# Projections and second attention of a four-part transformer kernel: first weights, constants and operands loaded and split one stage earlier; a column group's weights split by step 12 of 16

### Which function is being tuned?

```python
x = x + tanh(g_xattn[0]) * L0_xattn(layernorm(x), ctx_2048, ...)   # attention 1
x = x + tanh(g_ffn[0])   * L0_ffn(layernorm(x), ...)               # experts
x = x + tanh(g_xattn[1]) * L1_xattn(layernorm(x), ctx_2048, ...)   # attention 2
x = x + tanh(g_ffn[1])   * L1_ffn(layernorm(x), ...)

# inside L1_xattn: 4 x 512 tokens, 512 channels, 8 groups of 2 heads of 128
ln_out = _ln(hidden_states, ln_w, ln_b)
q  = _ln(_fp8_linear_pertensor(ln_out, wq,  wq_scale,  q_in_scale),  qln_w,  qln_b)    # 2048 columns
qx = _ln(_fp8_linear_pertensor(ln_out, wqx, wqx_scale, qx_in_scale), qxln_w, qxln_b)   # 2048 columns
k  = _ln(_fp8_linear_pertensor(ln_out, wk,  wk_scale,  k_in_scale),  kln_w,  kln_b)    # 1024 columns
v  =     _fp8_linear_pertensor(ln_out, wv,  wv_scale,  v_in_scale)                     # 1024 columns
kx, vx = split(cond @ w_kv_x.T)        # kx normalised too
core, xout = _gqa(q, k, v), _gqa(qx, kx, vx)
# _div_clamp_fp8(x, s): clip(x / s), to bfloat16, to float8 and back
```

### Which lines change?

- In `l1_projections`, the scaling, centring, rounding and subtraction of the next group's slice k go to steps 3k, 3k+1, 3k+2 and 3k+3 (4k, 4k+1, 4k+2, 4k+3 before). The raw weights are asked for at step 11 of two groups earlier (step 0 of one group earlier before).
- The raw weights of group 0 are loaded in step 3 of `combine_norm`, into a buffer that the two stages share. The constants by kind are loaded and worked out in the experts stage, into buffers that stay.
- `combine_norm` no longer waits at its end for its stores of xq, the keys and the values; the projections wait for them ahead of the loads that need them. TensorE's first tile waits for the low parts one depth slice at a time. ScalarE scales slice k+1 of group 0 ahead of rounding slice k.
- In the last column group (v), SyncE loads the attention's operands of groups 0 and 1 at steps 3 and 5, and ScalarE and GpSimd split those of group 0 at steps 8 to 15. The attention starts without them to make.
- The attention's inverse of `smooth` moves from the start of VectorE's work into its sequence.
- A `Mem` without semaphores of its own no longer ends with a clearing and a barrier.

The core of the diff:

```diff
@@ combine_norm, sync
+                if r == 3:
+                    sp.wait_ge(w_centred, 2 * KT)
+                    sp.dma_start(Wr[:], wT[:, :, 0:CG]).then_inc(carry.w_in, 16)
...
-            for h in range(2):
-                sp.wait_ge(v_stored[h], 16 * NT)
-                sp.wait_ge(k_stored[h], 16 * NT)
-                sp.wait_ge(xq_stored[h], 16 * CHUNKS // 2)
@@ l1_projections, sync
-            w_load(0)
-            sp.dma_start(ins[:], ...)
-            sp.dma_start(ws[:], ...)
-            sp.dma_start(lnw[:], ...)
-            sp.dma_start(lnb[:], ...)
             for r in range(NT):
+                for h in range(2):
+                    sp.wait_ge(carry.xq_stored[h], 16 * 2 * (r // 4 + 1))
                 x_load(0, r)
+            w_load(1)
+            for h in range(2):
+                sp.wait_ge(carry.vx_stored[h], 16 * NT)
+                sp.wait_ge(carry.kx_stored[h], 16 * NT)
...
-                if r == 0 and not last(i):
-                    w_load(i + 1)
+                if r == 11 and not (isinstance(i, int) and i >= NCG - 2):
+                    w_load(i + 2)
...
+            def next_operands(seg, i, r):
+                if last(i) and r in (3, 5):
+                    if r == 3:
+                        for h in range(2):
+                            sp.wait_ge(stored[h], 16 + 16 * sum(COUNTS[k] for k in NORM) // 2)
+                            sp.wait_ge(v_stored[h], 16 + 16 * NT // 2)
+                    load_group(sp, t, carry, (r - 3) // 2, (r - 3) // 2)
@@ l1_projections, tensor
-                if r == 0:
+                first = isinstance(i, int) and i == 0
+                if r == 0 and not first:
                     pe.wait_ge(w_lo.sem, w_lo.done(i))
...
                 for k in range(KT):
+                    if r == 0 and first:
+                        pe.wait_ge(w_lo.sem, w_lo.part(i, k))
@@ l1_projections, scalar
-                if r % 4 == 0:
-                    scale(i + 1, r // 4)
-                if r % 4 == 2:
-                    hi(i + 1, r // 4)
+                if r % 3 == 0 and r // 3 < KT:
+                    scale(i + 1, r // 3)
+                if r % 3 == 2 and r // 3 < KT:
+                    hi(i + 1, r // 3)
...
+            def next_hi(seg, i, r):
+                if last(i) and r >= NT // 2:
+                    k = r - NT // 2
+                    slot = OPERANDS[k]
+                    act.wait_ge(carry.raw_in[0], LOADS * 16)
+                    nc.scalar.copy(carry.hi[:, 0, slot], carry.raw[:, 0, slot]).then_inc(carry.op_hi.sem, 1)
...
-            act.wait_ge(consts, 9)
+            scale(0, 0)
             for k in range(KT):
-                scale(0, k)
+                if k + 1 < KT:
+                    scale(0, k + 1)
                 hi(0, k)
@@ l1_projections, vector
-                if r % 4 == 1 and not last(i):
-                    centre(i + 1, r // 4)
+                if r % 3 == 1 and r // 3 < KT and not last(i):
+                    centre(i + 1, r // 3)
@@ l1_projections, gpsimd
-                if r % 4 == 3 and not last(i):
-                    lo(i + 1, r // 4)
+                if r % 3 == 0 and 0 < r <= 3 * KT and not last(i):
+                    lo(i + 1, r // 3 - 1)
...
+            def next_lo(seg, i, r):
+                if last(i) and r >= NT // 2:
+                    k = r - NT // 2
+                    slot = OPERANDS[k]
+                    pool.wait_ge(carry.op_hi.sem, carry.op_hi.part(0, k))
+                    nc.gpsimd.tensor_tensor(carry.lo[:, 0, slot], carry.raw[:, 0, slot], carry.hi[:, 0, slot],
+                                            ALU.subtract).then_inc(carry.op_lo.sem, 1)
@@ l1_attention
-            load(0, 0)
-            load(1, 1)
...
-            act.wait_ge(c_done, 1)
-            for k, slot in enumerate(ORDER):
-                operand_hi(0, 0, slot, k)
...
-            for k, slot in enumerate(ORDER):
-                operand_lo(0, 0, slot, k)
@@ l0_experts
+            load_kind_constants(sp, g, t, k_in)      # sync, ahead of the loop over the lots
...
+            kind_constants(dve, v, g, k_in, k_done)  # vector, at the end
+def load_group(sp, t, carry, n, rb):
+    QT = S // P
+    tok, gr = n // G1 * S, n % G1
+    for br in range(BR1):
+        for base, slot, heads in ((br * H1, Q_ + br * HPG, HPG), (BR1 * H1 + br * G1, K_ + br, 1)):
+            row = (gr * heads + base) * DH1
+            sp.dma_start(carry.raw[:, rb, slot:slot + heads], t["lnT"][bass.ds(row, heads * DH1), bass.ds(tok, S)]
+                         .rearrange("(h p) t -> p h t", p=P)).then_inc(carry.raw_in[rb], 16)
+        sp.dma_start(carry.raw[:, rb, V_ + br].rearrange("p (k c) -> p k c", k=QT),
+                     t["v1"][br, bass.ds(tok, S), bass.ds(gr * DH1, DH1)]
+                     .rearrange("(k p) c -> p k c", p=P)).then_inc(carry.raw_in[rb], 16)
```

### Where does the old version spend its time?

The page is one execution under the profiler, slowest core; times in us unless marked ns, Lnnn a source line. Parts: engine busy times, 40 slices in busy tenths (PEclk is TensorE's granted clock), DMA queues, the critical chain, the costliest instruction groups (busy, mean ns, idle before and its releaser), DMA issues. The chain is left out here.

```text
span 3395.5 us, 57647 instructions
## 1 busy us (share of the span) xinstructions
PE 2967.9 (87%) x15511; PEld 2362.9 (70%) x15542; DVE 2407.9 (71%) x4803; ACT 2095.9 (62%) x4247; POOL 1345.9 (40%) x1667
## 2 busy tenths in 40 slices
PE   6859898687999969859999969999999999899677
PEld 4636665475888858647777758888888888687444
DVE  6759998764667568746666259899999899525387
ACT  3458887331666546536666468888888888422254
POOL 3400000513000066235555257777777777331122
PEclk9979999897999989979999989999999999899899
DMA  5776553405778478754546532322222232476200
GB/s 181 242 167 150 147 144 97 135 35 192 261 256 281 157 236 248 186 152 136 171 142 183 178 111 93 93 91 93 83 82 86 92 93 67 141 253 204 73 22 28
DMA packets 403247, 490.88 MB, mean 145 GB/s; under 512 B 36388, under 2 KB 251828, under 8 KB 403092
## 3 DMA queue, kind: packets, MB, share of 16 engines
q1 hardware_dynamic: 391140, 440.31, 43.1%
q0 software_dynamic: 11952, 48.78, 4.1%
HBM read 312.69 MB, written 176.31 MB: 144 GB/s over the span
## 5 line engine op out<-in xcount | busy, mean ns | idle before, releaser
L2810 POOL TENSOR_SCALAR h_probs<-h_exp,h_rowsum_inv 128x512 f32<-128x512 f32 x512 | 357.9, 699 | 271.8 <-PE h_pT L2660 258.7
L2736 DVE TENSOR_REDUCE h_neg_max<-h_scores 128x1 f32<-128x512 f32 x512 | 349.4, 682 | 110.5 <-PE h_scores L2652 110.3
L2702 ACT ACTIVATE h_exp<-h_scores,h_neg_max 128x512 f32<-128x512 f32 x512 | 355.8, 695 | 113.8 <-DVE h_neg_max L2736 104.6
L2797 POOL TENSOR_TENSOR h_lo<-h_raw,h_hi 128x512 fp32r<-128x512 f32 x256 | 330.3, 1291 | 48.6 <-ACT h_hi L2691 48.6
L2749 DVE TENSOR_TENSOR h_probsT_lo<-h_pT,h_probsT_hi 128x512 fp32r<-128x512 f32 x512 | 348.6, 681 | 0.0
L2390 PE MATMUL g_pQ<-g_w_hi,g_x 128*128 (+1 forms) x640 | 275.1, 430 | 61.4 <-POOL g_w_lo L2513 60.0
L2660 PE MATMUL h_pT<-ident,h_probs 128*128 128x128 f32 x2048 | 306.8, 272 | 0.9 <-POOL h_probs L2810 0.8
L2660 PEld LDWEIGHTS h_pT<-ident,h_probs 128*128 128x128 f32 x2048 | 255.2, 141 | 69.0 <-POOL h_probs L2810 2.0
L2711 ACT CAST h_probsT_hi<-h_pT 128x512 fp32r<-128x512 f32 x512 | 301.1, 588 | 0.9 <-PE h_pT L2660 0.9
L2390 PE MATMUL g_pQ<-g_w_lo,g_x 128*128 (+1 forms) x640 | 260.3, 407 | 0.0
L2673 PE MATMUL h_pO<-h_probsT_hi,h_hi 128*128 128x512 f32 x512 | 244.5, 477 | 0.0
(11 more groups left out here) (418 smaller groups left out, 8347.4 us busy)
## 6 DMA issues: line engine op xcount, KB each, us to landing
e_w_raw<-in_w SPq DMA_DIRECT2D x24, 1792.0 KB, 7.7
lnT<-g_out SPq DMA_DIRECT2D x160, 256.0 KB, 2.3
h_raw<-lnT SPq DMA_DIRECT2D x64, 512.0 KB, 5.2
e_w_raw<-in_w SPq DMA_DIRECT2D x24, 896.0 KB, 9.7
b_q_stack<-qk SPq DMA_DIRECT2D x64, 256.0 KB, 7.0
b_k_stack<-qk SPq DMA_DIRECT2D x64, 256.0 KB, 8.9
xq<-f_out SPq DMA_DIRECT2D x16, 1024.0 KB
g_x<-xq SPq DMA_DIRECT2D x64, 256.0 KB, 2.9
```

The costliest lines, as they stand in the source:

```text
L2702: nc.scalar.activation(Pr[:, r % 4], pS[r % 2][:], ACT.Exp, bias=nmax[:, r % 4:r % 4 + 1], accum_out=rsum[:, r % 4:r % 4 + 1]).then_inc(ex ...
L2736: v.tensor_reduce(nmax[:, r % 4:r % 4 + 1], pS[r % 2][:], axis=AX, op=ALU.max, negate=True).then_inc(nmax_done.sem, 1)
L2797: nc.gpsimd.tensor_tensor(Lo[:, gb, slot], Raw[:, gb, slot], Hi[:, gb, slot], ALU.subtract).then_inc(op_lo.sem, 1)
L2810: nc.gpsimd.tensor_scalar(Pn[:, r % 4], Pr[:, r % 4], rinv[:, r % 4:r % 4 + 1], 1.0, ALU.mult, ALU.mult).then_inc(norm_done.sem, 1)
```

### How long did it take before?

| | |
|---|---|
| median of 3 runs | 3400.31 us (3397.11 to 3408.0) |
| profiled execution, its own time | 3397.18 us |
| its span in the profile | 3395.5 us |
| TensorE matmul busy | 2967.9 us (87%) |
| TensorE weight load | 2362.9 us (70%) |
| VectorE | 2407.9 us (71%) |
| ScalarE | 2095.9 us (62%) |
| GpSimd | 1345.9 us (40%) |
| mean granted TensorE clock | 0.951 |

### What happened to the run time?

The kernel now needs 1.6% less time.

| | before | after |
|---|---|---|
| median | 3398.71 us | 3344.62 us (3335.5 to 3347.56) |
| ratio, with its 95% interval | | 0.9836 (0.9822 to 0.985) |
| span of the profiled execution | 3395.5 us | 3345.8 us |
| TensorE matmul busy | 2967.9 us | 2955.3 us |
| granted TensorE clock, mean | 0.951 | 0.956 |

What follows compares the result with a forecast made beforehand. TensorE was taken to set the pace in the projections, idle at group borders and both stage ends. Gains of 36, 15 and 17 us made 68, so 3400.3 - 68 = 3332 us, range 3316 to 3352.

Steps and rivals of the forecast that it cites:

- The borders, forecast as 36 us: Projections, between column groups: low-part waits and the lowered clock behind them go with the last part due at step 12; 36 us.
- 1.6 us of lowered clock behind each: Projections, first tile after a border wait: 3.87 us at half clock against 2.27 for the next; 14.4 us in all.
- 2 us for the value groups: Projections, the two borders of the value groups: they add about 2 us to the gain.
- The start of the stage, forecast as 15 us: Projections' start: constants and weights already there 10 us, missing store wait about 4, TensorE's first-quarter start 5, less 4; 15 us.
- took off 4 us for it: Projections' start: second group's weights queue behind sixteen operand loads and ScalarE waits in order; 4 us off the gain.
- The start of the attention, forecast as 17 us: Second attention's start: operands split ahead let it start some 21 us sooner, of which 4 may be given back; 17 us.
- the 21 us summed: Second attention, first score: with operands split ahead it should start some 21 us sooner, having waited 26.6 us.
- the sum had 4: Value tiles: load issues between SyncE's stores, and ScalarE waiting for those loads ahead of its copies, may give back 4 us.
- The strongest way to a slower kernel: Long attention: fewer pauses lower TensorE's granted clock; 3% of 2968 us is 89 us, so 3421 us; slower given 0.02.

### Why was the prediction right, and where it was missized?

The forecast was 3332 us with a range of 3316 to 3352. The measured time is 3344.62 us, inside the range, and faster as forecast; but the gain was 54.1 us where 68 were summed.

**Main cause.** TensorE paced the projections and stood at every border between two of the twelve column groups (512 output columns over 16 token tiles each) until GpSimd had made the last low part of the next weights, 2.23 us at most of them; the tile behind such a pause ran at half clock, 3.87 us instead of 2.27. With the four weight slices split by step 12 of 16 and the raw weights asked for a group earlier, an ordinary group (one that neither loads operands of the next kind nor follows one that does) takes 36.5 us instead of 40.6 to 40.8. This part alone, in the kernel before, gained 30.9 us (3398.19 to 3367.28); between the first products of the first and the last group its profile shows the same 30.9 (444.5 to 413.6 us). It is more than half of the 54.1.

**The borders, forecast as 36 us.** The sum took nine waits (60.0 us less the one of 40.8), 1.6 us of lowered clock behind each, and 2 us for the value groups; alone, the part brought 30.9. The waits for low parts did all go. What the sum left out is that the groups that load the next kind's operands do not shrink: counted from 0, group 3 took 42.6 us and group 7 43.1 us after, 40.4 and 40.5 before; in three other kernels with the same split and the same early request they took 40.0 to 42.0 and 40.0 to 43.5 us. Their traffic (5 MB of loads and 4 MB of stores in a group) was to fit into less time, the two output buffers came free late (ScalarE waited 62.2 us in 57 waits for stores, 26.1 us in 42 before), and TensorE stood 10.1 us behind ScalarE. With the raw weights asked for at the group's first step again these groups took 38.2 and 38.3 us, but the groups behind them 44.3 and 43.6. In the profiles ordinary groups gained about 4 us each, groups 4 and 8 gained 5.8 and 4.9, and groups 3 and 7 lost 2.2 and 2.6.

**What the borders hung on.** The forecast put the gain down to the spacing of the splits alone, and said nothing of when the raw weights land. That step was incomplete, and it is luck for the forecast that the change moved the request as well. With the spacing put back to four steps and the early request kept, ordinary groups took 39.0 to 40.6 us; with the spacing kept and the request put back to the group's first step they took 40.4 to 40.6 too, with no wait for low parts at all. There ScalarE stood about 3.5 us at such a border for the 1 MB of weights, 42.5 us over the ten borders behind group 0, and TensorE behind it. In the kernel before, the pause at the border had hidden that transfer. Two limits of nearly the same size lay on each other, and the change took away both.

**The start of the stage, forecast as 15 us.** With the first weights and the constants loaded a stage earlier, it brought 9.7 us by the profiles: the first product came 21.0 us sooner after VectorE's last work ahead of it, and group 0 took 48.4 us, 11.3 more than the 37.1 that it took with the borders' change alone. The forecast had the cause (the second group's weights queue behind sixteen operand loads, and ScalarE waits for them in order) and took off 4 us for it. The missized term is this one: ScalarE waited 11.31 us for them, and asking for these weights behind the fourth operand load instead of the sixteenth brought group 0 to 36.2 us and the kernel to 3327.48. No run took this part out by itself, so the shares of the earlier loads, of the missing wait for stores and of the first tile's finer waits in the 21.0 us are not told apart. The Trainium skill's page "TensorE: Matmul & The Clock Gate", in "Architectural detail: the array is 16× 32×32, not 1× 128×128", has ScalarE's queue as strictly first in, first out. By that rule the squares of the second token tile cannot pass a scaling whose weights have not come, and the trace agrees: they ran at 1481.60, right behind it, while TensorE stood idle for 9.06 us.

**The start of the attention, forecast as 17 us.** With the first operands loaded and split in the last column group, the first score waited 4.1 us instead of 26.57, a little more than the 21 us summed; but the last column group took 9.5 us longer with the twelve operand loads among its stores than without them, where the sum had 4. With this part alone taken out, the stretch from that group's first product to the first score took 55.8 us instead of 42.8, 13.0 us more, and the kernel 14.6 us more (3359.21).

**The clock.** The strongest way to a slower kernel was a lower granted clock in the attention, since TensorE pauses less. It did not come: from the first score to the output stage's first product it took 957.5 us after and 959.8 before, the granted clock of that stretch was 0.99 in both, and the mean over the kernel went from 0.951 to 0.956. At a border before, products started 0.43 us apart behind the pause (granted clock 0.54 over that tile) and 0.23 us apart a tile later:

```profile
1520.34 0.63 PE L2390 MATMUL g_pQ<-g_w_lo,g_x 128*128 x1
1520.77 0.63 PE L2390 MATMUL g_pQ<-g_w_hi,g_x 128*128 x1
...
1524.02 0.40 PE L2390 MATMUL g_pQ<-g_w_lo,g_x 128*128 x1
1524.25 0.39 PE L2390 MATMUL g_pQ<-g_w_hi,g_x 128*128 x1
```

The Trainium skill's page "TensorE: Matmul & The Clock Gate", in "Wait — 56ns, not 53.3ns?", gives 426.7 ns for 512 columns at 1.2 GHz and 215.7 ns at 2.4 GHz; the trace agrees with both levels, the faster one within 15 ns.

**What stays open.** The changed kernel's stages ahead of the projections ended 6.6 us later than before (1453.3 against 1446.7 us), a loss that no part of the forecast has. 4.6 us of it are there at the last product of the first layer's routing (732.1 against 727.5 us), ahead of the constants that the change loads in the experts stage. Two kernels with the changed kernel's code in these stages had 726.5 and 726.7 there, and their stages ahead of the projections ended at 1445.6 and 1446.0 us; one with the old code had 732.0 and 1450.0. So neither the added constants nor the head starts are its cause. What sends a build one way or the other was not settled.

### What carries over to other kernels?

A wait that ends last often covers a second one nearly as long: before counting on its removal, look for what lands during the pause (here a 1 MB transfer whose wait behind the first group grew from 8.8 to 42.5 us when only the first limit was gone). Work moved ahead into a full stretch is paid in that stretch's queues: a request that an in-order engine will meet first belongs ahead of bulk loads that are needed later, and twelve loads put among small stores stop those who wait for the stores. Measure such a change by the lengths of its periods, not by the total, which other stages can shift by several microseconds.

### What did the runs show of the hardware?

- In the stages ahead of the changed ones, seven profiles fell into two sets: the last routing product started at 726.5 to 727.5 us in three kernels and at 732.0 to 733.8 us in four, whatever code the two halves of the program had.
- Behind a pause of 2.23 us the next tile took 3.87 us instead of 2.27, at half clock: such a border cost 1.7 times its pause. Two pauses of 2.25 us, in the kernel with the splits put back to four steps, had a tile of 2.31 and 2.30 us behind them, at full clock. The length of a pause alone did not settle which of the two came.
